# Half of a 64-expert mixture by rows that transfers spread over the partitions, in place of transposed products

### What is the reference?

```python
def _L0_ffn_ref(x, gate_w, lattice_weights, out_w, out_b, ln_g, ln_b):
    logits = jnp.einsum('bsd,ed->bse', x, gate_w)
    top_logits, indices = jax.lax.top_k(logits, TOP_K)          # TOP_K = 6 of 64
    scores = jax.nn.softmax(top_logits, axis=-1)
    W_sel = lattice_weights[indices]                            # 64 x 64 each
    xW = jnp.einsum('bsd,bskde->bske', x, W_sel)
    lattice_out = jnp.einsum('bske,bsk->bse', xW, scores)
    proj = jnp.einsum('bsd,ed->bse', lattice_out, out_w) + out_b
    h = x + proj
    ...                                                         # a layer norm with ln_g, ln_b
...
h = h + _L0_attn_ref(_layernorm(h, axis=-1), ...)
h = h + _L0_ffn_ref(_layernorm(h, axis=-1), ...)
h = h + _L1_attn_ref(_layernorm(h, axis=-1), ...)
...                                                             # L1 ffn, L2, L3
```

### What does the change do?

In each pass the first 32 experts keep the old way, in 8 steps instead of 16. For the other 32 the work is done with the features on the partitions. TensorE transposes `prob`, so that each expert's weights of all 512 tokens of the pass are one row on one partition (`p_rows`). SyncE then issues 32 transfers; each reads one such row of 2 KB from SBUF 64 times and writes it to 64 partitions (`spread`, in four groups of 8 transfers). VectorE multiplies a group by the features `x_twice` in two instructions of 128x1024, and TensorE multiplies the scaled group by `lat` with 512 columns at a time. All products add up in one PSUM bank that both chains share; a product with a row of zeros opens it. The normalized rows are written twice (`xd`) so that one transpose gives both copies of the features. Further `hold`s are put ahead of other waits of TensorE.

```diff
 # SyncE
             for i in range(PASSES):
+                sp.wait_ge(p_rows_ready, i + 1)
+                for g in range(4):
+                    for q in range(4):
+                        for half_ in range(2):
+                            e = 2 * (4 * LT + 4 * g + q) + half_          # LT = 4
+                            src = p_rows[e:e + 1, :].unsqueeze(1).to_broadcast([1, D, 2 * T])
+                            sp.dma_start(spread[g][D * half_:D * half_ + D, q, :], src).then_inc(spread_ready[g], 16)
                 sp.wait_ge(closed, 2 * i + 2)
                 sp.dma_start(rows[:, 4 * i:4 * i + 4, :], h_all[:, 4 * i:4 * i + 4, :]).then_inc(stored, 16)
 # TensorE
             def project(n, lhs, weight, at=2, ready=feat_ready):
                 width = weight.shape[1]
+                hold(0, 2)
...
-                hold(3, 21)
-                for x in range(17):
-                    if x < 16:
+                lat_sum = bank(0, 3)
+                def lattice_spread(g):
+                    for q in range(4):
+                        if q % 2 == 0:
+                            pe.wait_ge(scaled, due(scaled, 2 * g + q // 2 + 1))
+                        last = mm(lat_sum[D * (q % 2):D * (q % 2) + D, :], lat[:, 4 * LT + 4 * g + q, :],
+                                  spread[g][:, q, :], start=False, stop=(g == 3 and q >= 2))
+                    return last
+                hold(0, 17)
+                pe.wait_ge(twice_ready, due(twice_ready, 1))
+                mm(lat_sum, causal_b[0:1, P:2 * P], diag_b[0:1].rearrange("p a n -> p (a n)")[:, 0:2 * T], start=True, stop=False)
+                for c in CH:
+                    pe.wait_ge(p_ready, due(p_ready, c + 1))
+                    for t in TILES:
+                        last = turn(bank(1, 2)[0:D, (2 * c + t) * P:(2 * c + t + 1) * P], prob[c][:, t, :])
+                last.then_inc(p_turned, 1)
+                hold(0, 4)
+                for x in range(2 * LT + 1):
+                    if x < 2 * LT:
...
+                        if 4 <= y < 7:
+                            lattice_spread(y - 4)
+                lattice_spread(3).then_inc(lattice_all, 1)
+                hold(0, 3)
...
                 features("L2_attn_in", xn, busy=9)
+                hold(2, 2)
...
+                hold(2, 5)
...
+                hold(2, 3)
...
 # ScalarE
+                for c in CH:
+                    a(x_twice[:, c * T:(c + 1) * T], bank(c, 3)[:, 0:T], ACT.Copy).then_inc(twice_ready, 1)
                 logits_exp(0, D)
-                for x in range(16):
+                act.wait_ge(p_turned, due(p_turned, 1))
+                a(p_rows[:], bank(1, 2)[0:D, :], ACT.Copy).then_inc(p_rows_ready, 1)
+                for x in range(2 * LT):
...
 # VectorE
+                def spread_scaled(g):
+                    dve.wait_ge(spread_ready[g], due(spread_ready[g], 128))
+                    if g == 0:
+                        dve.wait_ge(twice_ready, due(twice_ready, 2))
+                    for b in (0, 2):
+                        v.tensor_tensor(spread[g][:, b:b + 2, :], spread[g][:, b:b + 2, :], bcast_heads(x_twice[:], 2),
+                                        ALU.mult).then_inc(scaled, 1)
-                for x in range(16):
-                    t, k8 = x // 8, x % 8
+                for x in range(2 * LT):
+                    k8, t = x // 2, x % 2
                     for c in CH:
...
+                    if x >= 4:
+                        spread_scaled(x - 4)
```

More of the change, by code:

```diff
@@ L50 @@
 CHUNKS = ((0, 1), (2, 3), (4, 5), (6, 7), (8, 9), (10,))
+LT = 4
 A_PASS = {
     "rstd_ready": 24, "l1_roped": 4, "l1_scales": 8, "a0_counts": 2, "a0_scores": 2,
-    "a0_probsT_ps": 2, "a0_avT_ps": 2, "a0_avT": 2, "a0_av": 2, "rows_turned": 18, "projection_ready": 18, "lattice_turned": 32,
-    "lattice_sum": 32, "l1_q_proj": 8, "qk_turned": 6, "l1_turned": 4, "at_scores": 24, "at_turned": 24,
+    "a0_probsT_ps": 2, "a0_avT_ps": 2, "a0_avT": 2, "a0_av": 2, "rows_turned": 18, "projection_ready": 18, "lattice_turned": 2 * 2 * LT,
+    "lattice_sum": 2 * 2 * LT, "lattice_p": 2, "lattice_p_turned": 1, "lattice_p_rows": 1, "lattice_twice": 2,
+    "lattice_spread_first": 128, "lattice_spread_second": 128, "lattice_spread_third": 128, "lattice_spread_fourth": 128,
+    "lattice_scaled": 8, "lattice_all": 1, "l1_q_proj": 8, "qk_turned": 6, "l1_turned": 4, "at_scores": 24, "at_turned": 24,
     "at_av": 24, "l1_outT_ps": 1, "l1_outT": 1, "l1_out": 1, "f1_turned": 2, "f1_sel": 2, "f1_maskTb": 2, "f1_maskT": 2, "f1_mask": 2, "f1_hid": 2,
@@ L58 @@
     "f2_hid": 2, "f2_y": 4, "f4_gu": 16, "f4_turned": 12, "a0_exp": 2, "a0_probsT": 2, "features_ready": 18,
[1 row of a table removed]
+    "logits_exp": 6, "lattice_zT": 2 * 2 * LT, "lattice_out": 2, "l1_sq": 6, "l1_k_roped": 2, "l1_k_sq": 2, "l1_var_ps": 4, "qk_ready": 6, "l1_qT": 4, "at_probs": 24,
     "at_probsT": 24, "l3_c_used": 2, "f2_maskT": 2, "f2_relu": 2, "f4_silu": 16, "f4_hT_first": 6, "f4_hT_second": 6, "f4_yT_ps": 1, "f4_yT": 1, "f4_rows": 1,
     "hotT_ready": 2, "hot_ready": 2, "a0_pen": 2, "a0_max": 2, "a0_probs": 2, "rows_ready": 18,
-    "variance_ready": 24, "logits_shifted": 6, "lattice_z": 32, "l1_q_used": 4, "qk_rows": 6, "l1_var": 6,
+    "variance_ready": 24, "logits_shifted": 6, "lattice_z": 2 * 2 * LT, "l1_q_used": 4, "qk_rows": 6, "l1_var": 6,
     "at_bias": 24, "l1_probs_divided": 16, "at_out": 20, "l3_probs_divided": 4, "l3_out": 2, "f1_z": 2, "f2_hot": 2, "f2_xm": 2, "f4_h": 16,
@@ L207, in build @@
         x3 = sb2("x3", [P, 2, D])
+        x_twice = pr[0][:, 0:2 * T]
+        p_rows = prT[0][0:D, 0:2 * T]
         ids_bc_i = att[0][0:D].rearrange("p a b -> p (a b)").bitcast(I32)
@@ L222, in step_src @@
             return room[:, at * (EXTRA + T):(at + 1) * (EXTRA + T)]
+        spread = [b[:].rearrange("p a q -> p (a q)").rearrange("p (b n) -> p b n", b=4) for b in att + qT]
         fold_T = zb[0][0][0:D, 0:2, :]
@@ L281, in build @@
             sem("lattice_" + n) for n in ("z", "turned", "zT", "sum", "out")]
+        p_ready, p_turned, p_rows_ready, twice_ready, scaled, lattice_all = [
+            sem("lattice_" + n) for n in ("p", "p_turned", "p_rows", "twice", "scaled", "all")]
+        spread_ready = [sem("lattice_spread_" + n) for n in ("first", "second", "third", "fourth")]
         at_scores, at_bias, at_probs, at_turned, at_probsT, at_av, at_out = [
@@ L563, in attention @@
                             turned_probs(0, 0)
+                        hold(c, 3)
                     pe.wait_ge(operands, due(operands, nth(ordinal, c)))
@@ L632, in banded @@
                     if s == 0:
+                        if c == 0:
+                            hold(2, 4)
                         pe.wait_ge(q_sq, due(q_sq, 5 + c))
@@ L772, in _ @@
                 project(TURN["L0_attn_out"], xT, w("L0_Wo"))
-                features("L0_ffn_in", xn, busy=22)
+                n = TURN["L0_ffn_in"]
+                hold(0, 22)
+                for c in CH:
+                    pe.wait_ge(rows_ready, due(rows_ready, nth(n, c)))
+                    for t in TILES:
+                        last = turn(bank(c, 3)[:, t * P:(t + 1) * P], xd[c][:, t].rearrange("p a d -> p (a d)"))
+                    last.then_inc(turned, 1)
                 project(TURN["L0_ffn_in"], xT, wide("L0_gate"))
                 lat = w("lattice").rearrange("p (e o) -> p e o", o=D)
-                hold(3, 21)
-                for x in range(17):
-                    if x < 16:
+                lat_sum = bank(0, 3)
[11 more added lines that the diff above has]
+                    pe.wait_ge(p_ready, due(p_ready, c + 1))
+                    for t in TILES:
+                        last = turn(bank(1, 2)[0:D, (2 * c + t) * P:(2 * c + t + 1) * P], prob[c][:, t, :])
[3 more added lines that the diff above has]
+                    if x < 2 * LT:
                         for c in CH:
@@ L789, in _ @@
                         y = x - 1
-                        t, k8 = y // 8, y % 8
+                        k8, t = y // 2, y % 2
                         for c in CH:
@@ L794, in _ @@
                                 r = slice(D * (q % 2), D * (q % 2) + D)
-                                last = mm(bank(c, 2)[r, t * P:(t + 1) * P], lat[:, k8 * 4 + q, :],
-                                          zT[y % 2][c][:, q * P:(q + 1) * P],
-                                          start=(k8 == 0 and q < 2), stop=(k8 == 7 and q >= 2))
+                                last = mm(lat_sum[r, (2 * c + t) * P:(2 * c + t + 1) * P], lat[:, k8 * 4 + q, :],
+                                          zT[y % 2][c][:, q * P:(q + 1) * P], start=False, stop=False)
                             last.then_inc(zsum_ready, 1)
+                        if 4 <= y < 7:
+                            lattice_spread(y - 4)
+                lattice_spread(3).then_inc(lattice_all, 1)
+                hold(0, 3)
                 for c in CH:
@@ L958, in features_and_products @@
```

(46 more changed lines are left out.)

### What does the profiler show before the change?

How to read it: one execution, slowest core, us unless ns; L and a number is a source line. 1 busy time by engine, 2 the same in 40 slices (tenths; PEclk the granted TensorE clock), 3 DMA queues, 4 the chain that set the end, 5 groups by cost and what they waited for, 6 DMA issues and landing times.

```text
span 1240.1 us, 21979 instructions
## 1 busy us (share of the span) xinstructions
PE 1128.7 (91%) x8525; PEld 825.8 (67%) x8525; DVE 771.0 (62%) x2902; ACT 542.5 (44%) x1430; POOL 153.4 (12%) x152
## 2 busy tenths in 40 slices
PE   5899999898889999999889999989889999998887
PEld 4768775675657876575656877567656886666564
DVE  6847578434566677745575757844566657845555
ACT  5713379211442538621352437921153335942144
POOL 0000160000001043000100016000100116000000
PEclk8979999968999999999999999999999999999999
DMA  8000000000000000000000000000000000000000
GB/s 210 2 1 1 1 1 2 1 1 1 1 1 6 2 1 1 2 1 1 1 1 5 2 1 2 1 1 1 1 1 6 1 1 2 1 2 1 1 1 5
DMA packets 4483, 8.43 MB, mean 7 GB/s; under 512 B 3026, under 2 KB 3859, under 8 KB 4124
## 3 DMA queue, kind: packets, MB, share of 16 engines
q1 hardware_dynamic: 4380, 7.04, 2.4%
HBM read 6.51 MB, written 0.52 MB: 6 GB/s over the span
## 4 chain that ended last, share of the span: by engine, by line
PE 63%; DVE 22%; ACT 6%; POOL 5%; issue 2%; DMA 1%; SPq 0%; POOLq 0%; DVEq 0%
PE ps L424 47%; PE ps L428 16%; POOL rstd L389 5%; DVE att L1908 2%; DVE parts L1421 2%; ACT pr L1117 1%; DVE qT L1908 1%; ACT pT L1052 1%; DMA vecs<-in_vecs 1%; ACT pr L1091 1%; DVE xn L1460 1%; DVE mv L1425 1%; DVE att L1706 1%; ACT prT L1107 1%; DVE mx L1600 1%
## 5 line engine op out<-in xcount | busy, mean ns | idle before, releaser
L424 PE MATMUL ps<-pack_early 128*128 128x128 f32 x1864 | 249.2, 289 | 0.2
L424 PEld LDWEIGHTS ps<-pack_early 128*128 128x128 f32 x1864 | 232.6, 202 | 12.0 <-issue 9.9
L389 POOL TENSOR_TENSOR rstd<-st,half 128x2 f32<-128x2 f32 x96 | 69.4, 737 | 985.2 <-DVE st L1428 867.6
L1091 ACT ACTIVATE pr<-ps,nb,exs 128x128 f32<-128x128 f32 (+1 forms) x256 | 127.0, 512 | 8.9 <-DVE nb L1528 8.9
L1686 DVE TENSOR_TENSOR zb<-xn,prob 128x512 f32<-128x512 f32 x128 | 81.7, 688 | 34.0 <-PE ps L428 33.5
L1071 ACT ACTIVATE xT<-ps 64x256 f32<-64x256 f32 (+1 forms) x64 | 24.2, 379 | 173.2 <-PE ps L428 173.2
L1151 ACT ACTIVATE zT<-ps 128x512 f32<-128x512 f32 x128 | 70.0, 595 | 66.5 <-PE ps L428 66.5
L428 PE MATMUL ps<-pack_early,pr 128*128 128x128 f32 x536 | 81.2, 287 | 15.1 <-DVE pr L1538 7.4
L428 PEld LDWEIGHTS ps<-pack_early,pr 128*128 128x128 f32 x536 | 59.1, 144 | 42.6 <-issue 14.6
L1525 DVE TENSOR_REDUCE mx<-ps 128x2 f32<-128x256 f32 (+1 forms) x128 | 65.4, 552 | 23.4 <-PE ps L424 13.4
L428 PE MATMUL ps<-pack_early,zb 128*128 128x128 f32 x512 | 70.4, 280 | 0.8 <-DVE zb L1686 0.8
(11 more groups left out here) (325 smaller groups left out, 1944.2 us busy)
## 6 DMA issues: line engine op xcount, KB each, us to landing
pack_late<-in_late SPq DMA_DIRECT2D x1, 2752.0 KB
pack_early<-in_early SPq DMA_DIRECT2D x1, 704.5 KB, 7.0
w<-in_late SPq DMA_DIRECT2D x2, 340.0 KB
pack_early<-in_early SPq DMA_DIRECT2D x1, 544.0 KB
att<-in_ids SPq DMA_DIRECT2D x1, 512.0 KB
tower_out<-pack_early SPq DMA_DIRECT2D x4, 128.0 KB, 2.0
pack_late<-in_late SPq DMA_DIRECT2D x1, 436.5 KB
vecs<-in_vecs SPq DMA_DIRECT2D x1, 224.0 KB
```

Source lines behind the costliest of these rows:

```text
L389: nc.gpsimd.tensor_tensor(rstd[c][:, 0:2], st[c][:, 2, 0:2], half[:, 0:1].to_broadcast([P, 2]), ALU.pow).then_inc(rstd_ready, 1)
L424: return nc.tensor.matmul(o, l, r, start=start, stop=stop, **k)
L1091: last = a(pr[c][:, 3 * P * e + at:3 * P * e + at + wd], bank(c, e)[:, at:at + wd], ACT.Exp, bias=nb[c][:, 2 * t + e:2 * t + e + 1], scale ...
```

### What were the times without the change?

| | |
|---|---|
| time, median of 3 runs (lowest to highest) | 1231.41 us (1221.26 to 1236.47) |
| profiled execution: time, span | 1242.41 us, 1240.1 us |
| its mean granted clock of TensorE | 0.967 |
| busy: TensorE, VectorE, ScalarE, GpSimd | 91%, 62%, 44%, 12% |
| chain that ended last: TensorE, VectorE, ScalarE, GpSimd | 63%, 22%, 6%, 5% |
| DMA: packets, bytes | 4483, 8.43 MB |

### What was predicted before the run?

TensorE bounded the lattice before; after the change the transfers would end the stage, saving 7 us a pass, 29 in four, less 2 or 3 us for added products: 1231 - 27 = 1204 us, range 1185 to 1650.

### What happened to the run time?

The kernel now needs 34.2% more time.

The changed kernel takes 1651.05 us (median of four runs, 1647.23 to 1654.33) against 1231.21 us before (four runs, one more than in the table above): ratio 1.3422, 95% interval 1.3364 to 1.348. The profiled execution has a span of 1652.5 us.

A forecast was written before the change was run, and what follows sets the result against it.

The forecast's parts named there:

- bound by issue (16 to 19 us): Lattice stage, each pass: SyncE's issues cost 0.5 to 0.6 us each, so 32 transfers take 16 to 19 us.
- by the engines (18 us at 14.8 GB/s each): Lattice stage, each pass: 4.2 MB of transfers over all sixteen DMA engines at 14.8 GB/s each take 18 us.
- some 21 us: Lattice transfers of a pass: SyncE starts near 403.5 us and the last transfer lands near 424 us.
- The prediction's strongest rival: Lattice transfers: one source partition delivers only 30 GB/s, 142 us a pass, kernel about 1680 us; four in ten with milder forms.
- the likeliest case: Whole kernel: transfers end the lattice stage, which saves 7 us a pass, and the kernel takes 1204 us.
- 26.4 us (402.1 to 428.5): Lattice stage: weights ready at about 402.0, last scaling, products and copy end near 428.5, against 435.9 before.
- 29 were forecast: Lattice stage: 7 us saved a pass, 29 us in four passes.
- The additional products of constants: TensorE's added products, 0.13 us each, give back 2 or 3 us where a wait is shorter.

### Why was the prediction wrong?

**The main cause.** Each of the 32 transfers a pass reads one SBUF partition 64 times, and one partition delivers 27.2 GB/s to the DMA engines together: with all transfers on one partition, 131,072 bytes took 4.81 us. Here, with the rows on neighbouring partitions, the 32 transfers took 131.8 us a pass, and the lattice stage 139.4 us instead of 33.8. The four stages grew by 421 us in the two profiled executions, and the median time by 420 us. When each transfer read 64 different partitions, with as many bytes and packets and the same destinations and number of issues (it then spreads other experts' weights), the kernel took 1208.41 us instead of 1651.05: the difference, 442.6 us, more than covers what the change lost. When the rows were first stored to DRAM and read 64 times from there, with the same sum, it took 1217.28 us.

**The step that failed.** The forecast of 1204 us took the transfers as bound by issue (16 to 19 us) or by the engines (18 us at 14.8 GB/s each). That rate was worked out from the traffic of the kernel before, mostly loads out of DRAM into many partitions. It says nothing of a single source that all the engines read. The question "from how many partitions does this transfer read?" had the answer one, and no row of the kernel before had such a source. In place of some 21 us the transfers took 131.8.

The prediction's strongest rival had just this mechanism: one partition that delivers 30 GB/s, 142 us a pass, a stage longer by 115 us, about 1680 us (its own terms, 4 x 115 us on 1231, make 1691). Measured were 31.8 GB/s, 131.8 us, 105.6 us and 1651.05 us. The rival held four chances in ten, and the likeliest case was put on the other side; the range's upper end, 1650, lay 1 us short. That its 30 GB/s came so close is partly luck: it was a guess, what two engines draw, while one partition gave 27.2 and the order of the rows brought that to 31.8.

**Why 31.8 and not 27.2.** Consecutive transfers read consecutive partitions, from partition 32 on. In the second pass every fourth transfer, from the eighth on, lands only 0.8 to 2.6 us after the one ahead of it, and all others from there on 3.8 to 5.8 us; short issues (2.76 and 1.59 us among those of 4.77) come in the same rhythm. The reading is that the source moves on there and for a moment two places deliver. With all transfers on one partition the short issues vanished and the kernel took 1747.4 us; with neighbours 8 partitions apart the intervals fell to about 2 us and the kernel took 1373.4 us. So partitions 8 apart can deliver at the same time, and four neighbouring partitions share one place, as far as the rhythm tells; a boundary was not tried alone. The Trainium skill ("SBUF — State Buffer", Door 1: The DMA port swizzle) states that four neighbouring partitions (with the four 32 above them) share a port and that one port has about 27 GB/s. The trace agrees, with 27.2 GB/s for one partition and the rhythm of four; that the four partitions 32 above share the port too, no run here shows.

**The rest of the sum.** Once the source kept up, the stage gained, but little more than half of what was forecast. The prediction put it at 26.4 us (402.1 to 428.5) from the first `zb` to the first output product, against 33.8 before. With 64 source partitions it took 29.5 to 30.1 us in the four passes, and in the kernel before 33.8 to 34.5: a gain of 17 us in four passes where 29 were forecast. The term that was too small is the issue: in the second pass the 32 issues ran from 376.9 to 399.8 us, 22.9 us instead of 16 to 19. An issue took about 0.64 us with the gap, which makes 20.5 us, and two of them were longer, 2.03 and 1.43 us.

The additional products of constants were put at 2 or 3 us in all. From the first output product to the next pass's first `zb` the kernel before took 255.4 and 254.2 us (264.2 after its first pass, where the granted clock fell), and the kernel with 64 source partitions 255.5, 255.8 and 256.4. That is about 1 us a pass, 3 to 4 us in all, near the forecast; but no run has these products alone.

That kernel gained 22 us in all, so some 8 us beyond the stages and the products remain. Its profiled execution and that of the kernel before differ by more, 1205.21 against 1242.41 us: besides the stages, by 12.7 us ahead of the first `zb` (90.7 against 103.5) and by 8.8 us in the stretch after the first pass, where the granted clock of the kernel before was 0.57 between 263 and 279 us. Whether the added products keep the clock up there was not tried alone, and the cause of these 8 us stays open.

**A second, small cost.** TensorE idles while the transfers are awaited, and the granted clock goes down with it. These are windows of the changed kernel (stretch, length, busy time and instructions of TensorE, its loads, VectorE, ScalarE, GpSimd, then granted clock, DMA share, GB/s):

```profile
493.00:500.00 7.00, 7.00 (x74) 6.13 (x74) 6.35 (x11) 3.75 (x7) 0.00 (x0) 1.00 0.60 20
500.00:540.00 40.00, 8.59 (x73) 6.67 (x73) 3.56 (x4) 3.37 (x6) 0.00 (x0) 0.58 0.86 32
...
620.00:627.00 7.00, 0.00 (x0) 0.00 (x0) 0.73 (x1) 0.00 (x0) 0.00 (x0) 0.50 0.61 22
628.60:632.60 4.00, 4.00 (x15) 1.87 (x11) 0.03 (x1) 0.66 (x2) 0.00 (x0) 0.50 0.00 0
```

The last window runs from the end of the last scaling to the first output product: 4.0 us at a granted clock of 0.50, the lower level of 1.2 GHz. The same stretch of the kernel with 64 source partitions took 2.0 us at 1.00:

```profile
403.90:405.90 2.00, 2.00 (x13) 1.09 (x12) 0.00 (x0) 0.66 (x2) 0.00 (x0) 1.00 0.00 0
```

Over the four passes it took 15.1 against 9.7 us, 5.4 us more. The transfers themselves, from the first issue to the last landing, took 527.5 against 94.9 us in the four passes, 432.6 us more. Together that is 438 of the 442.6 us.

### What carries over to other kernels?

Price a transfer at its narrower end: count how many partitions it reads, and how many neighbours in the queue read the same ones, before dividing the bytes by sixteen engines. A row that had to reach many partitions was better read from DRAM here, even with a store ahead of it (1217.28 us, 1.0% below the kernel before), than 64 times from one partition (1651.05 us). An issue that takes far longer than its usual 0.6 us need not be the cost of issuing: with another source alone it fell from 4.77 to 0.60 us, and with a single source partition each long issue ended about half a microsecond after the landing of the transfer three places ahead. Look at what the transfers ahead of it read and write.

### What did the runs show of the hardware that was not expected?

The order of the transfers was worth 278 us: the same rows, read in steps of 8 partitions instead of one after the other, took the kernel from 1651.05 to 1373.4 us. Transfers that followed one another in one queue went faster together only as far as they read different places. And a busy share of the DMA engines is no sign of bytes moved: over 80% went with 34 GB/s from one partition, and about 60% with 144 GB/s from 64, as this window of the kernel with 64 source partitions shows (columns as above):

```profile
372.00:400.00 28.00, 24.69 (x224) 19.17 (x224) 20.36 (x47) 9.43 (x19) 0.00 (x0) 0.94 0.62 144
```
